# Feed-forward of the last two batches taken as one: 512 moving columns in the gate and up products, in a gated cross-attention block with experts

## The chip, the cores and the metric

The kernel runs on all 8 cores of one Trainium2 chip. Each core takes 4 of the 32 batches and needs nothing from the others. Its engines are TensorE (PE in the profile, with its weight loads as PEld), VectorE (DVE), ScalarE (ACT), GpSimd (POOL) and SyncE (SP), which issues every DMA here. The metric is the device time of the slowest core in microseconds. Three runs of the kernel before took 174.69, 176.49 and 193.62 us, median 176.49.

## The reference

For each batch of 256 rows of 256 features:

```python
x = x + tanh(g_xattn) * attention(layernorm(x), ctx)   # 16 heads of 16, 77 keys a batch
x = x + tanh(g_ffn) * ffn(layernorm(x))

def ffn(x):
    shared = (silu(x @ shared_gate) * (x @ shared_up)) @ shared_down       # width 256
    probs = softmax(x @ router); keep the 2 largest of 8 as coef, others 0
    gate, up = x @ experts_gate[e], x @ experts_up[e]                       # 8 experts, width 128
    routed = sum over e of coef[e] * ((silu(gate) * up) @ experts_down[e])
    return routed + shared
```

All experts are computed for all rows and weighted afterwards, so the feed-forward is 10 chunks of 128 hidden features for a batch: 2 of the shared part and 8 experts. Everything is float32.

## The kernel before

**Products in parts.** A float32 operand `v` of the feed-forward and of the scores is held as a rounded part `hi` and a rest `lo = v - hi`, both in a faster float format. A product is then three matmuls, hi by hi, lo by hi and hi by lo (`PARTS`). The rest has to be made by an engine: ACT writes `hi` (a cast), then DVE or POOL writes `lo` (a subtraction).

**A batch of attention.** `norm` (ACT), `turn_x` (transposes on PE), `x_out`, `queries`, eight steps of `scores`, `maxima` (DVE) and `exps` (ACT) through the two banks of `ps_s`, `turn_p` and `probs_out`, `attend`, `normalise`, `turn_o`, `attended_out`, `out_proj`, `residual`. `keys_spread` (POOL) lays the keys of a batch out for the scores. Then the second norm: `norm2_stats` (DVE), `inv_std2` (POOL), `norm2` (ACT), `turn_x2` (PE), `x2_hi` (ACT, L606), `x2_lo` (DVE, L783), which leave `x2T`.

**A batch of feed-forward.** `route` gives the router's logits, `top2` and `coefs` (DVE, L787 to L824) the two coefficients of a row, `turn_coefs` (PE) turns them, `coefs_out` (ACT) takes them out, and SP writes them to DRAM and reads them back spread over all partitions (`spread_coefs`, L268 and L277). For each chunk `m`: `gate_up` (12 matmuls of 256 moving columns into one of the two banks of `ps_gu`), `gate_tanh` (ACT), `gate` (DVE, or POOL for chunks 3, 6 and 9), `hidden` (DVE, L838), `weighted` (POOL, L967, for experts), `hidden_hi` (ACT, L638), `hidden_lo` (POOL, L972), `down` (6 matmuls of 256 columns, accumulated over the chunks in `ps_d`). Three hidden buffers (`HBUF`) are in turn, so `hidden` of chunk n waits for `hidden_lo` of chunk n - 3. `add_up` adds the result to `x1`, and `store` sends it out.

**Weights.** The feed-forward weights come in six pieces. For each, `weights_hi` (ACT, L648) casts and `weights_lo` (DVE L858 for piece 0, POOL L977 for the others) subtracts. `gate_up(0, 0)` waits for pieces 0 and 1.

**Order.** Each engine's instructions stand in a list written out by hand at the end of its block (PE behind `keep_warm(70)`), and semaphores tie them together. An engine takes its list strictly in order: an instruction that waits holds up all behind it. Work of several batches is mixed, so that matmuls of the feed-forward of one batch fill the time in which the attention of the next one waits for ACT, DVE and POOL. The last chunk of batch 3 is `column_of(3, 9)`, a shared one, since the shared chunks go last there.

Of the kernel before, what the change touches and what calls it, by code (L numbers as in the profile page):

```python
# [20 lines left out]
P = 128  # L21
# [28 lines left out]
HBUF = 3  # L50

# [11 lines left out]
def column_of(b, m):  # L63
    return (m + NSH) % NCH if b == B - 1 else m


def lo_on_dve(n_ch):
    return n_ch >= NCH * B - NSH


def gate_on_pool(n_ch):
    return n_ch < NCH * (B - 1) and n_ch % NCH in POOL_GATES


def build(nc, x, ctx_in, consts_in, bo_in, wq_in, wk_in, wv_in, wo_in, wr_in, wg_in, wu_in, wd_in, out):
    with ExitStack() as ctx:
# [50 lines left out]
        vn = sb("vn", [LK, HPM, KD, B, VC])  # L127
# [13 lines left out]
        x2T = sb("x2T", [P, 2, 2, KD, S], F32R)  # L141
# [17 lines left out]
        hf = sb("hf", [P, HBUF, S])  # L159
        h2 = sb("h2", [P, HBUF, 2, S], F32R)  # L160

# [11 lines left out]
        def d_cols(b, t):  # L173
            return ps_s[:, 0, 0:D] if b == B - 1 and t else ps_d[:, t * D:(t + 1) * D]

        def p_bank(c):
# [18 lines left out]
         f_exp, f_sum, f_inv, f_hot, f_sel, f_cf, f_gu, f_thp, f_th, f_sg_dve, f_sg_pool, f_h, f_hc, f_hhi, f_hlo, f_hlo_dve, f_y, f_ylast, f_acc,  # L195
         f_cTp, f_cT, c_out, st_out) = sems(
            "f_stat f_mv f_eps f_rstd f_xh f_xTp f_xThi f_xTlo f_lgp f_lg f_top f_topi f_topf f_sub "
            "f_exp f_sum f_inv f_hot f_sel f_cf f_gu f_thp f_th f_sg_dve f_sg_pool f_h f_hc f_hhi f_hlo f_hlo_dve f_y f_ylast f_acc "
            "f_cTp f_cT c_out st_out")
        l_coef = sems("l_coef0 l_coef1")  # L200

# [28 lines left out]
        def _(sp):  # L230
# [63 lines left out]
            sp.wait_ge(st_out, 16 * (B - 1 + TPB))  # L294

        @block.tensor
        def _(pe):
# [134 lines left out]
            def route(b):  # L432
# [15 lines left out]
            def gate_up(b, m):  # L448
# [12 lines left out]
                c = column_of(b, m)  # L461
                for w2, at in ((wg, 0), (wu, S)):
                    n = 0
                    for k in range(KD):
                        for a, w in PARTS:
                            last = mm(ps_gu[:, n_ch % 2, at:at + S], w2[:, w, k, c * P:(c + 1) * P], x2T[:, b % 2, a, k],  # L466
                                      start=(n == 0), stop=(n == 3 * KD - 1))
                            n += 1
# [8 lines left out]
            def down(b, m):  # L477
# [3 lines left out]
                pe.wait_ge(*halved(n_ch))  # L481
# [4 lines left out]
                if m == 0 and b == B - 1:  # L486
                    pe.wait_ge(a_exp, NSTEP * B)
                for t in range(TPB):
                    for n, (a, w) in enumerate(PARTS):
                        last = mm(d_cols(b, t), h2[:, n_ch % HBUF, a, t * P:(t + 1) * P], wd[:, w, column_of(b, m)],  # L490
                                  start=(m == 0 and n == 0 and (t == 0 or b == B - 1)), stop=(m == NCH - 1 and n == 2),
                                  skip_group_check=True)
                    if n_ch == NCH * B - 1:
                        last.then_inc(f_ylast, 1)
                if n_ch < NCH * B - 1:
                    last.then_inc(f_y, 1)

            keep_warm(70); keys(0); keys(1); keys(2); turn_x(0); values(0); values(1); queries(0); keys(3)
            scores(0, 0); scores(0, 1); bias_through_wo(); scores(0, 2); scores(0, 3); turn_p(0, 0, 0); turn_x(1)
            scores(0, 4); turn_p(0, 0, 1); scores(0, 5); turn_p(0, 0, 2); queries(1); scores(0, 6); scores(0, 7)  # L500
            attend(0, 0); scores(1, 0); turn_p(0, 1, 0); turn_p(0, 1, 1); turn_p(0, 1, 2); scores(1, 1)
# [546 lines left out]
```

## Time and profile before

| | us |
|---|---|
| runs | 174.69, 176.49, 193.62 |
| the profiled execution's own time | 175.91 |
| its span, core 0, the slowest | 173.8 |
| the spans of the 8 cores | 171.7 to 173.8 |
| busy in core 0: PE, PEld | 162.7, 154.2 |
| busy in core 0: DVE, ACT, POOL | 97.1, 100.1, 111.0 |

The span goes from the first to the last instruction of a core; the execution's own time is 2.1 us more. Matmuls overlap in the profile: each is shown for about 280 ns, though one starts every 110 to 140 ns, so their rate is read from the start of one group to the start of the next, or from a row of the chain, which counts the overlap once. The chain of waits is followed back from the last instruction, and each piece of it names what held the end back at that point.

### The profile page before, as it was taken

Reading aid. Unit: us, or ns where it says so; the run is one execution under the profiler, and the core shown is the slowest. Engines: PE = TensorE matmul, PEld = TensorE weight load, DVE = VectorE, ACT = ScalarE, POOL = GpSimd, SP = SyncE. Lnnn points to the kernel's source line nnn. Section 1 sums busy time; section 2 is a strip of 40 time slices with the busy share of each in tenths; the row PEclk is TensorE's granted clock in tenths of the full one; section 3 lists DMA queues with packets and bytes.
Section 4 is the critical chain, followed back from the end, with each engine's and each line's share of the span. In section 5 each row is a group of like instructions: output and inputs, shape, how many; then the busy total and the mean of one; then the engine's idle time right before and its main releaser. Section 6 shows DMA issues by size and latency. Waiting matters only on the chain.

```text
span 173.8 us, 3749 instructions; the slowest of 8 cores (171.7 to 173.8 us)
## 1 busy us (share of the span) xinstructions
PE 162.7 (94%) x1266; PEld 154.2 (89%) x1266; DVE 97.1 (56%) x298; ACT 100.1 (58%) x298; POOL 111.0 (64%) x142
## 2 busy tenths in 40 slices
PE   7797797887999999999999999999999999999993
PEld 7674595676898999999999999999999999999992
DVE  1176578919477396458476547267646462353352
ACT  2268999977926498695485655834416515333440
POOL 8566266978993358897861974434518747688540
PEclk9999999969999999999999999999999999999999
DMA  4897168400000610000421000000071000710001
GB/s 94 209 329 268 38 140 283 167 4 0 0 0 0 196 53 0 6 2 0 138 109 50 10 0 4 2 4 0 2 247 60 0 0 2 245 60 4 0 0 60
DMA packets 6109, 12.11 MB, mean 70 GB/s; under 512 B 709, under 2 KB 3916, under 8 KB 5580
## 3 DMA queue, kind: packets, MB, share of 16 engines
q1 hardware_dynamic: 6092, 11.89, 22.0%
q8 instruction: 10, 0.16, 0.4%
q14 instruction: 7, 0.06, 0.1%
HBM read 10.47 MB, written 1.08 MB: 66 GB/s over the span
## 4 chain that ended last, share of the span: by engine, by line
PE 77%; ACT 8%; DVE 7%; DMA 3%; issue 3%; SPq 1%; DVEq 0%; ACTq 0%
PE ps_gu L466 32%; PE ps_d L490 14%; PE ps_c L397 7%; PE ps_c L416 5%; ACT pr L585 4%; PE ps_s L365 3%; DMA wk<-in_wk 3%; PE ps_a L336 3%; PE ps_c L384 2%; PE ps_s L490 2%; PE ps_b L384 2%; ACT qs L575 1%; DVE wg L858 1%; DVE pT L747 1%; PE ps_a L428 1%
## 5 line engine op out<-in xcount | busy, mean ns | idle before, releaser
L972 POOL TENSOR_TENSOR h<-hf,h 128x256 fp32r<-128x256 f32 x38 | 27.9, 737 | 14.9 <-ACT h L638 14.7
L466 PE MATMUL ps_gu<-x2T,wg 128*128 128x256 f32 x240 | 36.5, 287 | 0.3 <-issue 0.3
L466 PE MATMUL ps_gu<-x2T,wu 128*128 128x256 f32 x240 | 35.3, 282 | 0.0
L585 ACT ACTIVATE pr<-ps_s,mx 128x77 f32<-128x77 f32 x128 | 30.8, 337 | 7.7 <-DVE mx L737 7.3
L466 PEld LDWEIGHTS ps_gu<-x2T,wg 128*128 128x128 f32 x240 | 31.4, 188 | 0.6 <-issue 0.5
L466 PEld LDWEIGHTS ps_gu<-x2T,wu 128*128 128x128 f32 x240 | 31.6, 188 | 0.0
L490 PE MATMUL ps_d<-wd,h 128*128 128x256 f32 x210 | 31.4, 286 | 0.0
L967 POOL TENSOR_TENSOR hf<-hf,ffn_whole 128x256 f32<-128x256 f32 x32 | 23.4, 735 | 9.1 <-DVE hf L838 7.0
L623 ACT ACTIVATE ffn_whole<-ps_gu 128x256 f32<-128x256 f32 x31 | 11.9, 384 | 28.9 <-PE ps_gu L466 28.8
L490 PEld LDWEIGHTS ps_d<-wd,h 128*128 128x128 f32 x210 | 27.5, 189 | 0.1
L950 POOL TENSOR_TENSOR kbd<-kt,consts 128x616 fp32r<-128x616 f32 x16 | 19.5, 1223 | 10.1 <-PE ps_s L365 5.4
L830 DVE SCALAR_TENSOR_TENSOR ffn_whole<-ffn_whole,ps_gu 128x256 f32<-128x256 f32 x31 | 13.0, 418 | 21.0 <-ACT ffn_whole L623 21.0
L838 DVE TENSOR_TENSOR hf<-ps_gu,ffn_whole 128x256 f32<-128x256 f32 x40 | 16.8, 422 | 11.5 <-POOL ffn_whole L959 9.8
L397 PE MATMUL ps_c<-vbd,pT 128*128 128x136 f32 (+1 forms) x160 | 20.1, 279 | 1.4 <-DVE pT L747 1.4
L397 PEld LDWEIGHTS ps_c<-vbd,pT 128*128 128x128 f32 (+1 forms) x160 | 19.2, 188 | 1.9 <-DVE pT L747 1.9
L737 DVE TENSOR_REDUCE mx<-ps_s 128x4 f32<-128x308 f32 x32 | 15.0, 473 | 7.4 <-PE ps_s L365 6.9
L638 ACT CAST h<-hf 128x256 fp32r<-128x256 f32 x40 | 16.1, 406 | 5.2 <-PE ps_s L490 2.4
L365 PE MATMUL ps_s<-kbd,qs 128*128 128x308 f32 x64 | 15.6, 339 | 2.0 <-ACT pr L585 1.3
L959 POOL TENSOR_TENSOR ffn_whole<-ffn_whole 128x256 f32<-128x256 f32 x9 | 6.6, 731 | 12.8 <-ACT ffn_whole L628 12.6
L365 PEld LDWEIGHTS ps_s<-kbd,qs 128*128 128x128 f32 x64 | 10.1, 193 | 4.5 <-DVE qs L730 3.0
L730 DVE SCALAR_TENSOR_TENSOR qs<-ps_a,consts,qs 64x256 fp32r<-64x256 f32 x16 | 7.7, 483 | 6.0 <-ACT qs L575 5.5
L416 PE MATMUL ps_c<-wo,oT 128*128 128x256 f32 x32 | 9.3, 442 | 0.8 <-ACT oT L600 0.8
(110 smaller groups left out, 242.5 us busy)
## 6 DMA issues: line engine op xcount, KB each, us to landing
ffn_whole<-coef_scratch SPq DMA_DIRECT2D x4, 1024.0 KB, 5.9
ffn_whole<-in_wg SPq DMA_DIRECT2D x2, 640.0 KB, 7.1
ffn_whole<-in_wu SPq DMA_DIRECT2D x2, 640.0 KB, 8.6
ffn_whole<-in_wd SPq DMA_DIRECT2D x2, 640.0 KB, 10.0
x<-in_x SPq DMA_DIRECT2D x4, 256.0 KB, 3.2
out<-x SPq DMA_DIRECT2D x3, 256.0 KB, 2.2
wk<-in_wk SPq DMA_DIRECT2D x1, 256.0 KB, 5.6
wq<-in_wq SPq DMA_DIRECT2D x1, 256.0 KB, 6.2
```

What stands on the lines that cost most here:

```text
L365: last = mm(ps_s[:, s % 2, 0:HALF], qs[:, g, t * P:(t + 1) * P], kbd[:, n, g], start=(n == 0), stop=(n == 1))
L397: last = mm(ps_c[:, m * VW:(m + 1) * VW], pT[0:rows, t, at], vbd[0:rows, i, :, m, b], start=(i == 0), stop=(i == NB - 1))
L416: last = mm(ps_c[:, t * D:(t + 1) * D], oT[:, m, t * P:(t + 1) * P], wo[:, m], start=(m == 0), stop=(m == KD - 1))
L466: last = mm(ps_gu[:, n_ch % 2, at:at + S], w2[:, w, k, c * P:(c + 1) * P], x2T[:, b % 2, a, k], start=(n == 0), stop=(n == 3 * KD - 1))
L490: last = mm(d_cols(b, t), h2[:, n_ch % HBUF, a, t * P:(t + 1) * P], wd[:, w, column_of(b, m)], start=(m == 0 and n == 0 and (t == 0 or b = ...
L585: last = nc.scalar.activation(pr[:, t, m, at:at + LK], ps_s[:, s % 2, j * LK:(j + 1) * LK], ACT.Exp, bias=mx[:, s, j:j + 1])
L638: nc.scalar.copy(h2[:, n_ch % HBUF, 0], hf[:, n_ch % HBUF]).then_inc(f_hhi, 1)
L737: V.tensor_reduce(mx[:, s], ps_s[:, s % 2, 0:HALF].rearrange("p (j k) -> p j k", j=HPS), AX.X, ALU.max, negate=True).then_inc(a_mx, 1)
L838: V.tensor_tensor(hf[:, n_ch % HBUF], ps_gu[:, c, S:2 * S], sg[:, c], ALU.mult).then_inc(f_h, 1)
L950: G.tensor_tensor(kbd[:, :, g].rearrange("p n (j k) -> p n j k", j=HG), kt[:, b, :, g].unsqueeze(2).broadcast_to([P, 2, HG, LK]), key_mask ...
L967: G.tensor_tensor(v, v, coef_rows[b % 2][:, column_of(b, m) - NSH], ALU.mult).then_inc(f_hc, 1)
L972: G.tensor_tensor(h2[:, n_ch % HBUF, 1], hf[:, n_ch % HBUF], f32(h2[:, n_ch % HBUF, 0]), ALU.subtract).then_inc(f_hlo, 1)
```

## The change

Batches 0 and 1 go as before. For batches 2 and 3 (`PB` = 2) there are new functions whose names begin with `pair_`. They take the chunk of both batches at once:

- `pair_gate_up(m)`: 12 matmuls of 512 moving columns, 256 of each batch, where there were 24 of 256. Gate and up have a bank each, in `ps_s` for even chunks and `ps_gu` for odd ones, so it can't begin before the scores of batch 3 are done.
- `pair_tanh`, `pair_sig`, `pair_hidden`: one instruction of 512 columns for two of 256. The gate never goes to POOL here.
- `pair_weighted`, `pair_hi`, `pair_lo`, `pair_down`: one for each batch, as before, `pair_down` also apart for each half of the rows. Five buffers (`PBUF`) are in turn, which lie in tiles of the attention that are free by then (`pr`, `pT`, `vbd`). The sums lie in four banks.
- The chunks go in the order shared, 8 experts, shared. The rest of the last one is made by DVE.

`x2T` has a third room, since the turned rows of batch 3 don't take the place of those of batch 1.

All five lists are written anew, those of the attention and of batches 0 and 1 too. `values_zero` on POOL, which stood first, stands behind `inv_std1(0)`.

```diff
+PB = B - 2
+PBUF = 5
-def column_of(b, m):
-    return (m + NSH) % NCH if b == B - 1 else m
+def column_of(m):
+    return (0, *range(NSH, NCH), 1)[m]
...
-        x2T = sb("x2T", [P, 2, 2, KD, S], F32R)
+        x2T = sb("x2T", [P, PB + 1, 2, KD, S], F32R)
...
+        def pair_bank(m, up):
+            return (ps_gu if m % 2 else ps_s)[:, up]
...
+            def pair_gate_up(m):
+                if m == 0:
+                    for b in (PB, PB + 1):
+                        pe.wait_ge(f_xThi, b + 1)
+                        pe.wait_ge(f_xTlo, b + 1)
+                    pe.wait_ge(a_exp, NSTEP * B)
+                elif m == 1:
+                    pe.wait_ge(f_h, NCH * PB)
+                else:
+                    pe.wait_ge(p_h, m - 1)
+                cols = slice(column_of(m) * P, (column_of(m) + 1) * P)
+                for up, (w2, done) in enumerate(((wg, p_gate), (wu, p_up))):
+                    n = 0
+                    for k in range(KD):
+                        for a, w in PARTS:
+                            last = mm(pair_bank(m, up).rearrange("p (b s) -> p b s", b=2), w2[:, w, k, cols], x2T[:, x2_room(PB)::x2_room(PB + 1) - x2_room(PB), a, k],
+                                      start=(n == 0), stop=(n == 3 * KD - 1))
+                            n += 1
+                    last.then_inc(done, 1)
+
+            def pair_down(b, m, t):
+                h = pair_h2[:, m % PBUF, b - PB].bitcast(F32R)
+                pe.wait_ge(p_hhi[b - PB], m + 1)
+                pe.wait_ge(*pair_halved(b, m))
...
+                for n, (a, w) in enumerate(PARTS):
+                    last = mm(d_cols(b, t), h[:, a, t * P:(t + 1) * P], wd[:, w, column_of(m)],
+                              start=(m == 0 and n == 0), stop=(m == NCH - 1 and n == 2))
+                last.then_inc(p_y[b - PB], 1)
...
+            def pair_hidden(m):
+                dve.wait_ge(p_sg, m + 1)
+                dve.wait_ge(p_up, m + 1)
+                if m >= PBUF:
+                    for b in (PB, PB + 1):
+                        dve.wait_ge(*pair_halved(b, m - PBUF))
+                V.tensor_tensor(pair_hf[:, m % PBUF].rearrange("p b s -> p (b s)"), pair_bank(m, 1), pair_sg[:, m % 2], ALU.mult
+                                ).then_inc(p_h, 1)
...
+            down(1, 5); gate_up(1, 9); turn_x2(3); down(1, 6); down(1, 7); down(1, 8); route(3); pair_gate_up(0)
+            pair_gate_up(1); down(1, 9); turn_coefs(3); pair_gate_up(2); pair_gate_up(3); pair_gate_up(4)
...
```

**The first 50 us, ACT.** From the copy of the transposed probabilities (`pT`) on, up to the copy of the attended values of batch 0 (`oT`); `wg`, `wu` and `wd` are weight casts, `qs` the queries, `pr` the exponentials, `xh` the norm. Before:

```order
L594 COPY pT<-ps_b 128x512
L648 CAST wu<-ffn_whole 128x2x640
L575 ACTIVATE qs<-ps_a,consts 64x256
L648 CAST wd<-ffn_whole 128x1280
L585 ACTIVATE pr<-ps_s,mx 128x77 x8
L551 ACTIVATE xh<-x,shift,rstd 128x256 x2
L600 COPY oT<-ps_b 128x512
```

And now:

```order
L648 COPY pT<-ps_b 128x512
L639 ACTIVATE pr<-ps_s,mx 128x77 x4
L717 CAST wg<-ffn_whole 128x2x640
L639 ACTIVATE pr<-ps_s,mx 128x77 x4
L629 ACTIVATE qs<-ps_a,consts 64x256
L654 COPY oT<-ps_b 128x512
L717 CAST wu<-ffn_whole 128x2x640
```

Three weight casts stood ahead of that copy, one of them further up in the list, and one stands there now; the norm of batch 2 has also gone behind it.

**The middle, PE, right behind `route(1)`.** `ps_s` are scores, `ps_d` is `down`, `vbd` is `attend`, and `coef` is `turn_coefs(1)`. Before:

```order
L365 MATMUL ps_s<-kbd,qs 128x308 x2
L490 MATMUL ps_d<-wd,h 128x256 x6
L365 MATMUL ps_s<-kbd,qs 128x308 x2
L490 MATMUL ps_d<-wd,h 128x256 x6
L397 MATMUL ps_c<-vbd,pT 128x136 x10
L474 MATMUL ps_a<-consts,coef 8x128 x2
```

And now:

```order
L417 MATMUL ps_c<-vbd,pT 128x136 x10
L494 MATMUL ps_a<-consts,coef 8x128 x2
L404 MATMUL ps_b<-consts,pr 128x128 x4
L385 MATMUL ps_s<-kbd,qs 128x308 x4
L340 MATMUL ps_a<-consts,xh 128x128 x4
```

The two scores and two `down` have gone from between `route(1)` and the turning of the coefficients that come out of it.

**The end, PE, right behind `route(3)`.** `ps_gu` and `ps_s` with `x2T` are gate and up, `wd` is `down`. Before:

```order
L490 MATMUL ps_d<-wd,h 128x256 x12
L466 MATMUL ps_gu<-x2T,wg 128x256 x6
L466 MATMUL ps_gu<-x2T,wu 128x256 x6
L466 MATMUL ps_gu<-x2T,wg 128x256 x6
L466 MATMUL ps_gu<-x2T,wu 128x256 x6
L474 MATMUL ps_a<-consts,coef 8x128 x2
```

And now:

```order
L529 MATMUL ps_s<-x2T,wg 128x512 x6
L529 MATMUL ps_s<-x2T,wu 128x512 x6
L529 MATMUL ps_gu<-x2T,wg 128x512 x6
L529 MATMUL ps_gu<-x2T,wu 128x512 x6
L508 MATMUL ps_d<-wd,h 128x256 x6
L494 MATMUL ps_a<-consts,coef 8x128 x2
```

Before, eight chunks of gate and up of batch 2 were done by `route(3)`; now all chunks of batches 2 and 3 come behind it.

## Rows read from the trace of the kernel before

**Rows 1.** The cores: span, mean granted TensorE clock.

```profile
core 0: 173.8 us, clock 0.990
core 7: 173.0 us, clock 1.000
```

**Rows 2.** The page's 40 slices of the span: tenths busy, tenths of the clock.

```profile
PE   7797797887999999999999999999999999999993
PEclk9999999969999999999999999999999999999999
```

**Rows 3.** The page: shares of the chain that ended last, by engine.

```profile
PE 77%; ACT 8%; DVE 7%; DMA 3%; issue 3%; SPq 1%; DVEq 0%; ACTq 0%
```

**Rows 4.** Stretches of core 0: busy us and count by engine, granted clock, DMA.

```profile
7.90:46.30 38.40, 32.50 (x187) 26.07 (x187) 25.72 (x66) 32.12 (x94) 26.74 (x26) 0.96 0.45 144
46.30:134.00 87.70, 87.34 (x702) 85.68 (x703) 52.86 (x170) 51.64 (x165) 54.13 (x75) 1.00 0.13 41
134.00:170.80 36.80, 36.80 (x310) 36.71 (x309) 16.66 (x54) 13.96 (x40) 24.02 (x34) 1.00 0.13 43
```

**Rows 5.** The same view for POOL alone: busy us, count, clock, DMA.

```profile
56.40:134.00 77.60, 46.65 (x68) 1.00 0.14 46
```

**Rows 6.** The chain of waits from 46 us on: start, us, what held.

```profile
79.58 2.32 PE ps_c L397 x20
...
103.59 0.56 PE ps_s L365 x4
...
118.00 2.87 PE ps_gu L466 x24
...
126.74 1.73 PE ps_c L416 x8
```

**Rows 7.** The timeline of PE: start, us, instructions, idle before and its releaser.

```profile
35.29 3.62 PE L416 MATMUL ps_c<-wo,oT 128*128 128x256 f32 x8 [0.76 <-ACT oT L600]
...
46.26 0.94 PE L466 MATMUL ps_gu<-x2T,wg 128*128 128x256 f32 x6 [0.32 <-issue]
```

**Rows 8.** One microsecond of core 0, columns as in rows 4.

```profile
36.00:37.00 1.00, 1.00 (x4) 0.72 (x4) 0.00 (x0) 1.00 (x6) 1.00 (x1) 0.50 0.00 0
```

**Rows 9.** The timeline of ACT, columns as in rows 7.

```profile
28.36 1.27 ACT L648 CAST wu<-ffn_whole 128x1280 fp32r<-128x1280 f32 x1
...
33.66 1.10 ACT L551 ACTIVATE xh<-x,shift,rstd 128x256 f32<-128x256 f32 x2
34.64 0.59 ACT L600 COPY oT<-ps_b 128x512 f32<-128x512 f32 x1
...
132.23 1.09 ACT L560 ACTIVATE x2h<-x,shift,rstd 128x256 f32<-128x256 f32 x2
```

**Rows 10.** The timeline of POOL.

```profile
0.74 4.63 POOL L941 MEMSET vbd<- 128x5440 f32 x1 [0.29 <-POOLq L1040]
...
31.00 4.15 POOL L977 TENSOR_TENSOR wu<-ffn_whole,wu 128x1280 fp32r<-128x1280 f32 x1
35.11 2.90 POOL L977 TENSOR_TENSOR wd<-ffn_whole,wd 128x1280 fp32r<-128x1280 f32 x1
...
152.84 1.45 POOL L967 TENSOR_TENSOR hf<-hf,ffn_whole 128x256 f32<-128x256 f32 x2 [0.46 <-DMA ffn_whole<-coef_scratch]
```

**Rows 11.** The timeline of DVE.

```profile
30.32 2.07 DVE L858 TENSOR_TENSOR wg<-ffn_whole,wg 128x1280 fp32r<-128x1280 f32 x1
...
77.52 0.19 DVE L790 TENSOR_REDUCE lg<-ps_a 128x16 f32<-128x32 f32 x1 [1.90 <-PE ps_a L444]
...
79.81 0.53 DVE L824 TENSOR_TENSOR coef<-ex,einv 128x16 f32<-128x16 f32 x1
...
128.50 0.75 DVE L766 SCALAR_TENSOR_TENSOR x<-ps_c,gains,x 128x512 f32<-128x512 f32 x1 [2.31 <-PE ps_c L416]
```

**Rows 12.** The timeline of SP: start, us of issue, what.

```profile
145.53 0.28 SPq L268 DMA_DIRECT2D coef_scratch<-coefT  x1
```

**Rows 13.** One tile's instructions: duration ns min, median, max.

```profile
L783 DVE TENSOR_TENSOR x2T<-ps_a,x2T x4: 680/682/691, 45.5 to 137.3; 128x512 fp32r<-128x512 f32 x4
```

More of the change, by code:

```diff
@@ L492, in down @@
                                   skip_group_check=True)
[L493 to L500, printed above, removed]
@@ L501, in _ @@
-            attend(0, 0); scores(1, 0); turn_p(0, 1, 0); turn_p(0, 1, 1); turn_p(0, 1, 2); scores(1, 1)
-            attend(0, 1); scores(1, 2); turn_o(0); scores(1, 3); out_proj(0); scores(1, 4); turn_p(1, 0, 0)
-            scores(1, 5); turn_p(1, 0, 1); turn_p(1, 0, 2); attend(1, 0); turn_x2(0); scores(1, 6); scores(1, 7)
-            turn_p(1, 1, 0); gate_up(0, 0); gate_up(0, 1); turn_p(1, 1, 1); turn_p(1, 1, 2); route(0)
-            gate_up(0, 2); attend(1, 1); turn_coefs(0); down(0, 0); turn_x(2); gate_up(0, 3); queries(2)
@@ new lines, in _ @@
+            scores(1, 5); turn_p(1, 0, 2); attend(1, 0); turn_x2(0); scores(1, 6); turn_p(1, 1, 0); scores(1, 7)
+            gate_up(0, 0); route(0); gate_up(0, 1); turn_p(1, 1, 1); turn_p(1, 1, 2); gate_up(0, 2); turn_coefs(0)
+            attend(1, 1); turn_x(2); gate_up(0, 3); turn_o(1); queries(2); gate_up(0, 4); down(0, 0); scores(2, 0)
+            gate_up(0, 5); scores(2, 1); out_proj(1); gate_up(0, 6); scores(2, 2); down(0, 1); scores(2, 3)
+            down(0, 2); turn_p(2, 0, 0); down(0, 3); scores(2, 4); gate_up(0, 7); scores(2, 5); turn_p(2, 0, 1)
@@ new lines, in _ @@
+            turn_x2(1); turn_p(2, 0, 2); gate_up(0, 8); down(0, 4); gate_up(0, 9); route(1); attend(2, 0)
+            turn_coefs(1); turn_p(2, 1, 0); scores(2, 6); scores(2, 7); turn_x(3); gate_up(1, 0); down(0, 5)
+            gate_up(1, 1); turn_p(2, 1, 1); turn_p(2, 1, 2); queries(3); down(0, 6); attend(2, 1); gate_up(1, 2)
+            scores(3, 0); down(0, 7); scores(3, 1); down(0, 8); turn_o(2); down(0, 9); scores(3, 2); gate_up(1, 3)
+            scores(3, 3); out_proj(2); scores(3, 4); turn_p(3, 0, 0); gate_up(1, 4); down(1, 0); scores(3, 5)
@@ L902, in _ @@
[L902 to L905 removed]
+            norm_stats(0); x_out(0); norm_stats(1); keys_lo(0); ones(); bv_spread(); queries_lo(0, 0)
@@ L995, in _ @@
[L995 to L998 removed]
+            inv_std1(0); values_zero(); keys_spread(0, 0); inv_std1(1); keys_spread(0, 1); keys_spread(0, 2)
```

298 lines of the change are left out of this document (165 added, 133 removed).

## The prediction

> **What bounds the kernel now.** I read the cores first. Core 0 is the slowest at 173.8 us and the only one whose mean granted clock is under 1; core 7 has 173.0 at full clock [rows 1]. The slices of the page then show two stages: up to about 46 us PE is busy 7 or 8 tenths, with one slice at a clock of 6 tenths, and from there it is at 9 to the end [rows 2]. The stretches say the same in numbers. From 7.90 to 46.30 PE is idle for 5.9 of 38.4 us while ACT is busy for 32.1; from 46.30 to 170.80 it is idle for 0.4 us [rows 4]. PE has 77% of the chain that ended last [rows 3]. So behind 46 us time is PE's work, and only less of it, or a new wait, changes the end. Ahead of 46 us PE waits for chains through ACT, DVE and POOL, and the order decides. The last 3.0 us are the last addition and its store.
>
> The profiled execution took 175.91 us, 2.1 more than its span. It lies 0.6 below the median of the runs shown, 176.49. A measurement here tells about 2% from no change, so faster means under 173.0 and slower over 180.0.
>
> **PE's rates.** A group of the chain counts time without overlap [rows 6]: 24 matmuls of 256 columns in 2.87 us are 0.120 each, 4 of 308 in 0.56 are 0.140, 20 of 136 in 2.32 are 0.116. Between 256 and 308 columns the price rises by 0.40 ns a column; under 256 it hardly falls.
>
> **Part 1, 512 columns.** 240 matmuls of 256 columns become 120 of 512. With 0.40 ns a column, one of 512 costs 120 + 256 x 0.40 = 222 ns. Rounding of 0.01 us in the row of 308 moves that by some 10 ns, and 308 columns at one column for each cycle of 2.4 GHz would cost 21.7 ns more than 256, which gives 227. I take 227: 120 x (240 - 227) = 1.6 us saved. The other end is a price in proportion to columns: nothing saved. By the low reading of 222 it is 2.2. PE has nothing else at that time, so the saving is on the path.
> The Trainium skill (TensorE: Matmul & The Clock Gate, Back-to-back issue gap) gives columns divided by 2.4 plus 2.5 ns for a warm matmul. By that rule the 12 pairs of a chunk would save 2.5 ns each, 0.3 us in all, and the sum would end 1.3 later. The row disagrees: 256 columns take 120 ns, not 109, so there is more than 2.5 ns that a wider matmul could share.
>
> **Part 2, the clock.** Between 36 and 37 us core 0 was granted 0.50, the lower level of 1.2 GHz [rows 8], after PE had waited again and again. Its first output projection took 3.62 us [rows 7], where a later one takes 1.73 [rows 6]. That is up to 1.9 us on core 0. Core 7 without it is 0.8 below, and a dip can come back on any core. I count -0.8, between 0 and -1.9.
>
> **Part 3, the first 46 us.** Now ACT has one weight cast (1.27 us) instead of three ahead of the copy of the attended values, and the norm of batch 2 (1.10) goes behind it too: 2 x 1.27 + 1.10 = 3.6 us less on ACT before 34.64 [rows 9]. DVE's rest of the weights, 2.07 us [rows 11], goes behind the normalising that the copy needs. If ACT alone were the bound the copy came 3.6 us earlier. It isn't: the spread of the values by DMA and the matmuls between them stand as before. Against it, the zeroing of `vbd`, 4.63 us of POOL at the very start [rows 10], now stands behind `inv_std1(0)` and ahead of the first `keys_spread`. In the worst case all 4.6 are waited for; but the first scores need the queries as well, and PE has keys, values and queries to do meanwhile. I take 2.0 gained, nearer to the ACT end, since two of its chains (casts and DVE's rest) move the right way. Ends: -3.6 and +4.6.
> POOL's first rest of the weights took 4.15 us and the next, of the same size, 2.90 [rows 10]; the 1.25 more fall where DVE's rest of the weights ran too, 30.32 to 32.39 [rows 11]. In the new order they needn't meet. The Trainium skill (SBUF — State Buffer, Who interferes with whom) says that a DVE instruction with two inputs in SBUF contends with a GpSimd one that reads there, and by that, the rows agree.
>
> **Part 4, the middle.** A chunk is 12 + 6 matmuls at 0.12, 2.16 us. Before, eight gate and up products of batch 2 ran ahead of `route(3)`. Now PE's work behind `turn_x2(3)` is 20 chunks less the 1.6, four `down` of batch 1 (2.9), eight small matmuls of routing (0.9) and two transposes (about 0.1): 45.5 us, where it was 36.8 [rows 4]. So about 9 us of work no longer fill the waits of the attention of batch 3. Where it shows:
> - From the router's logits to the coefficients DVE takes from 77.52 to 80.34, 2.8 us [rows 11]. Behind `route(1)` PE now has only `attend`, 2.3 us: 0.5 waited. Behind `route(2)` it has the projection and one `down`, 1.73 + 0.72: 0.4.
> - `residual(3)` stands behind `coefs(2)` on DVE. Coefficients end 2.8 - 1.7 = 1.1 us after the projection. From a projection's end (128.47) to the end of the second norm (133.32) it takes 4.85 us [rows 6, 9, 11], so `turn_x2(3)` is ready 5.95 behind the projection; PE's work between is 5.2 and the 0.4 waited: 0.35 short.
> - `down` of chunks 7 and 8 of batch 1 wait for POOL, which does `inv_std2(3)` first: 0.5, by my estimate from its 0.73 us an instruction [rows 10].
> - Scores of batches 2 and 3, whose exponentials queue on ACT between tanhs and casts: 0.75, an estimate.
>
> Together +2.5. The low end is 0, as before. The high end: POOL worked 46.7 of the 77.6 us up to 134 [rows 5] and idled 31. If that idle time stays, the stretch can't shrink by the 9 us, and the end is 9 late.
>
> **Part 5, the pairs.** What hides each step: tanh of 512 at about 0.59, as ACT's copy of that width [rows 9], and two DVE operations of 0.68 [rows 13] make 2.0 us against 2.7 of a pair of products; there are two sets of banks. The coefficients of batch 3 go out and come back from 145.53 to 152.84 [rows 10, 12], 7.3 us, with the turn and the copy 7.9. PE has five pairs of products and three `down` by then, 14.7 us, and needs 7.9 + 2.6 for weighting, cast and rest: 4.2 spare. POOL has 32 instructions of 0.73 left, to 31.3 us; the `down` of the last of them stands 33.3 behind: 2.0 spare. Cost 0. If the coefficients are 4 us late, or POOL 2, PE waits the rest. The tail of 3.0 us is the same: the last sum is of 256 columns and the last store 128 KB.
>
> **Sum.** 173.8 - 0.8 - 1.6 - 2.0 + 2.5 = 171.9 us of span, and 2.1: **174.0**.
>
> **Rivals.**
> - *The middle stays dense* (0.20). The lists are close to what the engines can do, as those of before, which left PE 0.4 us of idle time in 124.5; the first stage gives 2.6. For it: POOL needs only 46.7 of 68 us there. Against it: the shortfalls above. 173.8 - 0.8 - 1.6 - 2.6 + 2.1 = 170.9.
> - *Width saves nothing* (0.10): time goes with columns. 308 columns at 0.140 are less than 256 at 0.120 in proportion, 0.144, which speaks against it, but by 4 ns only. 174.0 + 1.6 = 175.6. The rule of the skill above would end near it.
> - *The dip comes again* (0.12) in the slowest core, as PE still waits before 46 us. It gives back the 0.8, or costs up to 1.9; between them 174.0 + 1.3 = 175.3.
> - *POOL becomes the bound of the middle, slower* (0.12). Its list serves the norms, keys, gates, weights and rests of three batches strictly in order, and three hidden buffers tie DVE to it. It keeps its 31 us of idle time, PE waits in front of `down` and of gate and up between `turn_x(3)` and `turn_x2(3)`. Price 9 - 2.5: 174.0 + 6.5 = 180.5. It decides from the point where POOL idles for more than about 22 us of that stretch; each us over it costs one.
> - The forecast itself: 0.46, its own range 172.4 to 175.6.
>
> **The numbers.** Under 173.0: the dense rival and a fifth of the forecast's own, 0.30. Over 180.0: the POOL rival, 0.12. Between: 0.58. The range from 170.6 to 177.4 leaves out half of the dense rival and the POOL rival, 0.2 or a little more, and takes in width at nothing together with a dip (176.9).
>
> **What would show it.** Groups of 12 `pair_gate_up` matmuls starting 2.72 us apart show part 1, 2.88 that width saves nothing. The first gate and up at 43 to 44 us on core 0 instead of 46.26 [rows 7] shows part 3. Idle time of PE between 50 and 120 us, with DVE's coefficients or ACT's norm as releaser, shows part 4; with POOL as releaser in front of `down`, the slow rival. Idle time of PE behind the first pair, ended by a rest that followed the coefficients' DMA, would say that part 5 was costed too low. PE waiting for `keys_spread` in front of the first scores, for longer than it did for the queries, would make part 3 wrong.

## The result, and the profile after

The changed kernel took 190.83 us (median of 4 executions, 190.42 to 190.95), the kernel before 175.75 in the same session: 1.088 times as long (95% interval 1.074 to 1.102). The prediction, 174.0 with a range up to 177.4, is wrong. The cores show at once that this is not one kernel that became slower everywhere (the profiled execution; span and mean granted clock, as in [rows 1]):

```profile
core 0: 170.6 us, clock 1.000
core 1: 170.7 us, clock 1.000
core 2: 188.8 us, clock 0.841
core 3: 188.9 us, clock 0.841
core 4: 188.6 us, clock 0.841
core 5: 188.6 us, clock 0.842
core 6: 170.7 us, clock 1.000
core 7: 170.9 us, clock 0.999
```

Four cores are **faster** than any core was before (171.7 to 173.8); four, in pairs, are 18 us longer at a lower clock. In the other three executions other pairs were down (2 to 5; 6 and 7; 2 and 3), at least one in each. This number can't be understood without those executions, so they are counted below: the kernel before has them as well, and its 193.62 is counted as one by its time, since the clocks of that execution are not on record.

The page's slices for core 3 show the clock from its fourth slice to its 37th at 8 tenths, with PE as busy as before [rows 2], and the chain is PE at 85% where it was 77% [rows 3]:

```profile
PE   7978988889999999999999999999999999999993
...
PEclk9998888888888888888888888888888888888999
...
PE 85%; DVE 4%; DMA 4%; POOL 2%; SPq 2%; issue 1%; ACT 1%; DVEq 0%; POOLq 0%
```

A slice is 4.7 us, so the fall lies within the third or at its end. The stretches of core 2 say where (busy us and count of PE, PEld, DVE, ACT, POOL, then the granted clock and DMA, as in [rows 4]):

```profile
7.00:12.50 5.50, 4.50 (x23) 3.58 (x24) 2.23 (x9) 2.83 (x7) 4.43 (x2) 1.00 0.93 285
12.50:12.60 0.10, 0.10 (x2) 0.10 (x1) 0.10 (x1) 0.10 (x1) 0.10 (x1) 0.86 0.75 282
12.60:44.00 31.40, 27.48 (x152) 22.80 (x151) 20.96 (x50) 25.30 (x79) 18.40 (x20) 0.81 0.42 134
44.00:124.00 80.00, 79.72 (x556) 78.03 (x555) 43.61 (x137) 47.61 (x149) 49.23 (x62) 0.81 0.10 31
124.00:172.40 48.40, 48.40 (x254) 43.27 (x254) 20.84 (x68) 16.74 (x42) 26.27 (x40) 0.81 0.16 50
...
172.60:188.80 16.20, 13.11 (x98) 12.31 (x96) 5.06 (x10) 2.26 (x7) 6.38 (x10) 1.00 0.10 32
```

The clock falls at 12.5 us and comes back between 172.4 and 172.6, though PE is still busy then. The first product of 512 columns starts at 138.46 us on this core, 126 us after the fall, so the width can't have caused it within this execution.

What the fall costs is read from the same products at either clock. The timeline of PE on core 1 (start, us, instructions):

```profile
125.87 1.56 PE L529 MATMUL ps_s<-x2T,wu 128*128 128x512 f32 x6
127.27 1.56 PE L529 MATMUL ps_gu<-x2T,wg 128*128 128x512 f32 x6
128.67 1.56 PE L529 MATMUL ps_gu<-x2T,wu 128*128 128x512 f32 x6
```

And on core 2:

```profile
140.13 1.75 PE L529 MATMUL ps_s<-x2T,wu 128*128 128x512 f32 x6
141.71 1.75 PE L529 MATMUL ps_gu<-x2T,wg 128*128 128x512 f32 x6
143.28 1.75 PE L529 MATMUL ps_gu<-x2T,wu 128*128 128x512 f32 x6
```

Six take 1.40 us at 1.00 (233 ns each) and 1.575 at 0.81 (262 ns). Taken for all of PE's work in 160 us at the lower clock, that loses, as an estimate, 160 x (1 - 1.40 / 1.575) = 17.8 us; the cores differ by 18.2. So the whole loss is the clock, and core 1 shows the change itself. Core 1 of the kernel before, the same columns as above:

```profile
34.00:44.00 10.00, 8.14 (x55) 6.95 (x54) 5.81 (x19) 9.10 (x27) 9.75 (x9) 1.00 0.01 2
44.00:124.00 80.00, 79.42 (x641) 77.83 (x642) 49.06 (x159) 48.41 (x156) 50.73 (x67) 1.00 0.08 31
124.00:171.90 47.90, 45.08 (x372) 44.62 (x370) 21.63 (x67) 17.49 (x50) 27.52 (x41) 1.00 0.18 62
```

And core 1 of the changed one:

```profile
44.00:124.00 80.00, 79.84 (x639) 78.29 (x639) 48.03 (x164) 51.36 (x161) 55.38 (x72) 1.00 0.13 44
124.00:170.70 46.70, 43.75 (x253) 38.03 (x252) 19.83 (x47) 13.78 (x33) 25.39 (x36) 1.00 0.12 40
```

From 44 to 124 us PE is idle for 0.16 us where it was 0.58, and behind 124 only the tail of 3.0 us is left.

### The profile page after: what moved, and what is told of

The parts are those of the page before. It is cut to its first block, busy times and chain, and to the rows that moved or that the text cites. A ratio compares the mean times of both kernels' runs of the same rounds, so it can differ in the third digit from the quotient of the medians.

```text
span 188.9 us, 3465 instructions; the slowest of 8 cores (170.6 to 188.9 us)
## 1 busy us (share of the span) xinstructions
PE 179.5 (95%) x1146; PEld 166.2 (88%) x1146; DVE 94.2 (50%) x281; ACT 96.9 (51%) x282; POOL 106.7 (56%) x139
## 4 chain that ended last, share of the span: by engine, by line
PE 85%; DVE 4%; DMA 4%; POOL 2%; SPq 2%; issue 1%; ACT 1%; DVEq 0%; POOLq 0%
PE ps_gu L486 17%; PE ps_c L417 12%; PE ps_d L508 8%; PE ps_s L529 8%; PE ps_gu L529 8%; PE ps_c L436 5%; PE ps_s L385 4%; DMA x<-in_x 4%; PE ps_a L356 3%; PE ps_b L404 2%; PE ps_c L545 2%; PE ps_d L545 2%; PE ps_b L545 2%; PE ps_a L545 2%; PE ps_c L404 1%; POOL kbd L1026 1%
## 5 line engine op out<-in xcount | busy, mean ns | idle before, releaser
L1048 POOL TENSOR_TENSOR h<-vn_room,h 128x256 fp32r<-128x256 f32 x20 | 14.6, 731 | 16.6 <-ACT h L692 16.6
L486 PE MATMUL ps_gu<-x2T,wg 128*128 128x256 f32 x120 | 20.9, 317 | 0.3 <-issue 0.3
L508 PE MATMUL ps_d<-wd,h 128*128 128x256 f32 x120 | 20.1, 313 | 0.0
L486 PE MATMUL ps_gu<-x2T,wu 128*128 128x256 f32 x120 | 19.4, 305 | 0.0
L1061 POOL TENSOR_TENSOR vbd<-pT,vbd 128x256 fp32r<-128x256 f32 x18 | 13.0, 740 | 10.6 <-ACT vbd L707 10.5
L486 PEld LDWEIGHTS ps_gu<-x2T,wg 128*128 128x128 f32 x120 | 18.1, 221 | 0.7 <-issue 0.5
L508 PEld LDWEIGHTS ps_d<-wd,h 128*128 128x128 f32 x120 | 18.0, 221 | 0.3
L486 PEld LDWEIGHTS ps_gu<-x2T,wu 128*128 128x128 f32 x120 | 17.8, 220 | 0.0
L1043 POOL TENSOR_TENSOR vn_room<-vn_room,ffn_whole 128x256 f32<-128x256 f32 x16 | 11.7, 733 | 7.9 <-DVE vn_room L903 7.9
L1056 POOL TENSOR_TENSOR pT<-pT,ffn_whole 128x256 f32<-128x256 f32 x16 | 11.5, 736 | 4.0 <-DMA ffn_whole<-coef_scratch 2.2
```

What stands on the lines that cost most here:

```text
L1043: G.tensor_tensor(v, v, coef_rows[b % 2][:, m - NSH], ALU.mult).then_inc(f_hc, 1)
L1048: G.tensor_tensor(h2[:, n_ch % HBUF, 1], hf[:, n_ch % HBUF], f32(h2[:, n_ch % HBUF, 0]), ALU.subtract).then_inc(f_hlo, 1)
L1061: G.tensor_tensor(h[:, 1].bitcast(F32R), pair_hf[:, m % PBUF, b - PB], h[:, 0], ALU.subtract).then_inc(p_hlo[b - PB], 1)
```

## The experiments

**What was asked.** Theory C: the loss is the fall of the clock alone; the rest of the change gains. Open was then whether the kernel brings the fall on, and by what. An execution is called *down* here if a pair of its cores had a mean clock under 0.9; all pairs that fell were 0-1, 2-3, 4-5 or 6-7. The runs lay on six chips, and only kernels on one chip can be compared, so this is the table to read (down of all, and the median of the executions that were not; the changed kernel itself ran on A, B and F only):

| chip | kernel | down | others, us |
|---|---|---|---|
| A | changed | 4 of 4 | none |
| A | before | 1 of 4 | 175.0 |
| B | after_again (changed) | 7 of 8 | 172.2 |
| B | pairs_256 | 5 of 5 | none |
| B | front_of_before | 2 of 6 | 172.7 |
| B | before_new_front | 4 of 7 | 178.8 |
| B | before | 0 of 11 | 175.7 |
| C | zero_first | 8 of 8 | none |
| C | front_again | 0 of 6 | 172.8 |
| C | tensor_old_front | 0 of 6 | 179.0 |
| C | warm_35 | 0 of 12 | 175.0 |
| C | before | 0 of 17 | 175.7 |
| D | warm_55 | 5 of 7 | 173.6 |
| D | queries_later | 3 of 7 | 173.6 |
| D | old_front_warm_60 | 1 of 12 | 174.3 |
| D | old_front_warm_80 | 0 of 6 | 173.3 |
| D | before | 1 of 17 | 175.8 |
| E | key_first | 0 of 6 | 172.9 |
| E | three_keys_first | 2 of 12 | 174.1 |
| E | front_third | 0 of 6 | 172.9 |
| E | before | 3 of 17 | 175.4 |
| F | after_third (changed) | 0 of 6 | 172.4 |
| F | key_first_again | 0 of 6 | 173.1 |
| F | warm_80 | 0 of 6 | 172.8 |
| F | before | 0 of 11 | 175.7 |

### The changed kernel again: after_again

> The changed kernel itself, once more. Its cores with a granted clock of 1.00 needed 169.6 to 171.5 us in the first four executions, the cores of one or two pairs at 0.84 some 188.9. Theory C (the clock): the loss lies in the pairs at 0.84 alone; if the kernel brings it on, again every execution or nearly every one ends at 190 to 191 us, with undisturbed cores at 170 to 171. Rival chance (the clock falls on any kernel now and then, and the first four were unlucky): some executions end at 172.5 to 173.5 us, about as often as the kernel before escapes. Rival work (the changed kernel is slow by itself): undisturbed cores over 173 us, which the first trace speaks against already.

7 of 8 executions ended at 189.8 to 190.7 us, one at 172.16. The 42 cores at full clock needed 170.2 us on average, those of the kernel before on this chip 172.1. Both rivals fall: most executions are down while none of the kernel before's 11 is, and the changed kernel by itself is the faster.

### The front: front_of_before, front_again, front_third, before_new_front

The first of these kernels takes TensorE's front, shown here, and those of the other three engines back; `before_new_front` does the reverse to the kernel before.

```diff
-            keep_warm(70); turn_x(0); keys(0); values(0); queries(0); values(1); keys(1); scores(0, 0); keys(2)
-            keys(3); scores(0, 1); bias_through_wo(); scores(0, 2); turn_x(1); turn_p(0, 0, 0); scores(0, 3)
...
+            keep_warm(70); keys(0); keys(1); keys(2); turn_x(0); values(0); values(1); queries(0); keys(3)
+            scores(0, 0); scores(0, 1); bias_through_wo(); scores(0, 2); scores(0, 3); turn_p(0, 0, 0); turn_x(1)
```

> The changed kernel with the orders of the kernel before on all four engines up to scores(0, 7) (about the first 20 us); all behind it, the pairs too, as changed. Theory C-front (the fall of the clock at about 12.5 us hangs on what TensorE and the others do ahead of it): the pairs of cores at 0.84 become rare again and the time is 172 to 174 us. Theory C-rest (it hangs on something further back, or on the program as a whole): still 190 to 191 us. On undisturbed cores: the new front was worth 0 to 0.5 us, so 170 to 172 us either way.

> The kernel before with the changed kernel's orders up to scores(0, 7) on all four engines, and nothing else of the change. Theory C-front: 190 to 193 us in most executions, with pairs of cores at 0.84. Theory C-rest: 174 to 176 us like the kernel before. Undisturbed cores 171.5 to 173 us.

With the old front 2 of 6 were down and the others took 172.6 to 172.8; the kernel before with the new front was down in 4 of 7, where it had been in 0 of 11. Both go the way of C-front, the first less far than it said, and the rest of the change may have a part too: with the old front 2 of 6 are down, in the kernel before 0 of 11. The pairs that fell in `front_of_before` had mean clocks of 0.823 to 0.850, where those of the changed kernel had 0.838 to 0.842; by an estimate from these means and spans they stayed at 0.81 for 150 to 180 us, not 160. `before_new_front` also missed its 171.5 to 173 us for the other cores, which needed 175.8 on average: all but one of them had a stretch at 0.50, 1.2 GHz, which the old front of that kernel has only now and then. Stretches of core 3:

```profile
30.00:36.00 6.00, 3.56 (x28) 3.20 (x28) 5.87 (x7) 3.44 (x11) 6.00 (x2) 1.00 0.31 105
36.00:40.00 4.00, 3.24 (x11) 2.42 (x10) 0.68 (x2) 3.89 (x12) 0.91 (x1) 0.67 0.01 4
```

PE stood idle for 2.4 of the 6 us ahead of it. The old front was timed twice more:

> front_of_before once more, for the count: the changed kernel with the orders of the kernel before on all engines up to scores(0, 7). It had 4 of 6 executions at 172.6 to 172.8 us and 2 at 192.5 to 192.8. The share of the latter between 1 and 4 in 8 if it lies between the kernel before (1 of 15) and the changed one (11 of 12); median 172.7 us, undisturbed cores 169.6 to 171.

> front_of_before a third time, for the count of falls and the time against the kernel before: 172.6 to 173.0 us median, ratio 0.983 to 0.987; 0 to 2 of some 8 executions at 192.5 us.

172.79 and 172.87 us, none down in 12. Over three chips the kernel is at 0.984, 0.986 and 0.986 of the kernel before (intervals from 0.979 to 0.990), with 2 of 18 executions down.

### The width: pairs_256

```diff
-                    n = 0
-                    for k in range(KD):
-                        for a, w in PARTS:
-                            last = mm(pair_bank(m, up).rearrange("p (b s) -> p b s", b=2), w2[:, w, k, cols],
...
+                    for b in (PB, PB + 1):
+                        n = 0
+                        for k in range(KD):
+                            for a, w in PARTS:
+                                last = mm(pair_bank(m, up)[:, (b - PB) * S:(b - PB + 1) * S], w2[:, w, k, cols],
```

> The changed kernel with each 512-column product of the pair stage made as two of 256 columns (batch 2, then batch 3), in the same order. On undisturbed cores 20 x 6 matmuls of 233 ns become 240 of 119.7 ns: +0.8 us, so 170.5 to 172.3 us. Theory C says nothing of the width, since the clock falls at 12.5 us and the first such product comes at 124 us: the same share of executions at 190 us or more. Rival (the wide products load the chip and the state is carried from one execution into the next): the 0.84 pairs go away.

The timeline of PE on core 0, at full clock:

```profile
125.55 1.60 PE L530 MATMUL ps_s<-x2T,wu 128*128 128x256 f32 x12
126.99 1.60 PE L530 MATMUL ps_gu<-x2T,wg 128*128 128x256 f32 x12
128.43 1.61 PE L530 MATMUL ps_gu<-x2T,wu 128*128 128x256 f32 x12
```

Twelve in 1.44 us against six in 1.40: 0.04 us in each of the 20 groups, 0.8 in all, and the cores at full clock need 171.1 us on average against 170.2. All 5 executions were down: with no gate or up product of 512 columns left the falls stay. The rival, a load of the wide products carried from one execution into the next, is out.

### One engine, one call: zero_first, tensor_old_front

```diff
-            inv_std1(0); values_zero(); keys_spread(0, 0); inv_std1(1); ...
+            values_zero(); inv_std1(0); keys_spread(0, 0); inv_std1(1); ...
```

> The changed kernel with one call moved: values_zero() (the clearing of vbd, 4.6 us) first on POOL again, ahead of inv_std1(0), as in the kernel before. So POOL is free between 8 and 11.5 us, when TensorE runs the first dense FP32 products. Theory overlap (the fall of the clock at 12.3 to 12.7 us comes from POOL's clearing lying beside those products): pairs of cores at 0.84 in 2 of 6 executions or fewer, as in front_of_before, median 172 to 174 us. Rival TensorE order (it is what TensorE itself runs from 7.8 us on): still nearly every execution at 190 us or more. Undisturbed cores 170 to 171.5 us.

8 of 8 down: POOL's clearing beside the dense products is not it. Cores at full clock needed 170.7 us, those of the changed kernel 170.2 on chip B, while those of the kernel before are alike on both chips (172.1): clearing early gains nothing.

> The changed kernel with the order of the kernel before on TensorE alone up to scores(0, 7): keys(0), keys(1), keys(2) ahead of turn_x(0), values(1) ahead of queries(0), and so on; the other engines keep the changed order, POOL's clearing at 7 to 11.6 us included. Theory TensorE order: pairs at 0.84 in a third of the executions or fewer, median 172 to 175 us. Theory overlap: nearly every execution still at 190 us or more.

0 of 6 down, on the chip where `zero_first` was down in 8 of 8. The two differ in TensorE's order and in the place of the clearing; `front_again`, with the clearing first and the old order on all engines, had none either. So on this chip the falls go with TensorE's order in the front, and none came with the old one, wherever the clearing stood. The time was 179.0 us, not 172 to 175. On core 3 the scores now wait for keys that POOL spreads later, and behind the waits the clock is at 0.50. That begins at about 18 us on this core, later than the falls do (12.3 to 12.9 us), so it isn't what kept them away. Stretches of core 3:

```profile
14.00:18.00 4.00, 1.45 (x7) 1.14 (x8) 2.78 (x7) 3.92 (x12) 2.60 (x4) 0.98 0.56 202
18.00:22.00 4.00, 2.77 (x11) 2.10 (x10) 1.81 (x4) 2.45 (x10) 1.43 (x2) 0.50 0.13 36
```

The longest of PE's waits in core 3 from 14 to 26 us (us in total, times, longest):

```profile
PE ps_s L385 <- POOL kbd L1026: 3.8, 2, 2.6
```

### The products ahead of the first data: warm_35, warm_55, old_front_warm_60, old_front_warm_80

```diff
-            keep_warm(70); turn_x(0); ...
+            keep_warm(35); turn_x(0); ...
```

and 55; 60 and 80 with the old front on all engines.

> The changed kernel with 35 instead of 70 of the small bf16 products that TensorE runs ahead of the first data, so that it stands idle from about 4 us to 7.8 us. If the fall at 12.5 us is set off by all that TensorE did since the start, it comes later or not at all, and the median is 172 to 176 us (the front may cost 1 to 2 us more where the clock is at 0.50 after the idle time). If only the dense products from 7.8 us on count, the share of executions at 190 us or more stays as it is.

0 of 12 down, 175.0 us. From 8 to 11 us, just where keys, values and queries run, the clock was at 0.51, by the stretches of core 1:

```profile
4.00:8.00 4.00, 1.39 (x14) 1.22 (x12) 0.43 (x4) 1.10 (x2) 3.22 (x5) 0.94 0.92 240
8.00:11.00 3.00, 3.00 (x9) 1.88 (x8) 1.74 (x7) 0.71 (x2) 2.58 (x1) 0.51 0.93 282
11.00:14.00 3.00, 3.00 (x15) 2.37 (x14) 1.38 (x5) 1.76 (x5) 2.39 (x5) 1.00 0.98 306
```

So this doesn't tell fewer products from a slower dense stretch. The next ones do, in part:

> The changed kernel with 55 of the 70 small bf16 products ahead of the first data, so that TensorE stands idle some 1.5 us before turn_x(0) at 7.8 us. With 35 the pairs at 0.84 were gone (0 of 12 executions) at the price of a stretch at 0.50 and 175.0 us. Theory amount (the fall of the clock grows likelier with what TensorE ran at full clock before the first dense FP32 products): clearly fewer falls than the 11 of 12 with 70, and if the clock stays at 1.00 through the pause, 172.2 to 173 us. Rival step (only the products from 7.8 us on at full clock count): as long as the clock is at 1.00 at 7.8 us, most executions are at 190 us or more.

> front_of_before (the orders of the kernel before up to scores(0, 7), the rest as changed) with 60 of the 70 small products. It had 2 of 12 executions at 192.5 us, the others at 172.6 to 173.0. Theory amount: none or one at 192 us and 172.6 to 173.2 us, since the pause before keys(0) is about 1 us. Rival step: 1 or 2 in 8 again. If the pause lets the clock go to 0.50, 174 to 176 us.

> front_of_before with 80 of these products in place of 70, so that TensorE has no pause ahead of keys(0) and keys(0) starts up to 0.5 us later. Theory amount: more executions at 190 us or more than 2 in 12, a third or more. Rival step: 1 or 2 in 8, the others at 172.8 to 173.5 us.

5 of 7, 1 of 12 and 0 of 6. With 55 the clock mostly stayed at 1.00 and the falls stayed too; 80 with the old front brought none. Theory amount had asked for clearly fewer falls with 55 and for more with 80, and both speak against it, by small numbers. Shortened to 60 the light products only cost: 174.3 us, with stretches at 0.50 in 6 of the 11 executions that were not down.

### Within TensorE's front: queries_later, key_first, three_keys_first

```diff
-            ... values(0); queries(0); values(1); keys(1); ...
+            ... values(0); values(1); queries(0); keys(1); ...
```

> The changed kernel with one exchange on TensorE: values(1) ahead of queries(0), as in the kernel before, the one other difference of the dense stretch from 8.8 to 12.4 us; keys(1) and all else stay. Theory order (queries(0) so early, ahead of values(1), sets off the fall): few executions at 190 us. Rival (the order within the dense stretch is nothing, its start at turn_x(0) and what follows it are): as before, 9 in 10 at 190 us. Undisturbed cores 170.3 to 171.5 us, as the first scores may come up to 0.9 us later.

3 of 7 down, beside 5 of 7 for `warm_55`: fewer than in the changed kernel on chips A and B, but it doesn't tell the two apart on its own chip. Inconclusive.

```diff
-            keep_warm(70); turn_x(0); keys(0); values(0); ...
+            keep_warm(70); keys(0); turn_x(0); values(0); ...
```

> The changed kernel with keys(0) ahead of turn_x(0) on TensorE, so that it lies in the pause before 7.8 us; all else as changed. Theory step (the dense stretch that starts anew with turn_x(0) at 7.8 us sets off the fall): the share of executions at 190 us or more sinks from 24 of 25 to a half or less. Theory queries (queries(0) ahead of values(1) is what counts, as queries_later hints with 3 of 7): it stays at 8 of 10 or more. Undisturbed cores 170 to 171 us.

> The changed kernel with keys(0), keys(1) and keys(2) ahead of turn_x(0), as the kernel before has them, but queries(0) still ahead of values(1). TensorE's stretch up to queries(0) is then that of the old front less one values product. Theory step: falls in a quarter of the executions or fewer. Theory queries: 8 of 10 or more at 190 us. Undisturbed cores 170 to 172 us, since turn_x(0) comes up to 1 us later.

0 of 6 (172.9 us) and 2 of 12 (174.1). I had taken this for the answer, but the changed kernel had not run on that chip. Hence the last three:

> The changed kernel a third time, on the chip of the two runs beside it. If the order of TensorE's front decides: 9 of 10 executions at 190 to 191 us, as on the chips before. If it was the chip on which key_first ran that did not fall: no link with the kernel, a share between that of key_first_again and of the earlier runs.

> The changed kernel with keys(0) ahead of turn_x(0), once more. If the order decides: 172.5 to 173.0 us and 0 or 1 execution of 6 or more at 190 us. Rival (its 6 of 6 was luck or the chip): half or more at 190 us.

> The changed kernel with 80 in place of 70 of the small bf16 products, which fill the pause of 0.5 to 0.9 us ahead of turn_x(0); the FP32 products keep their order. Theory pause: few or no executions at 190 us, 172.5 to 173.2 us. Theory stretch (what counts is the order turn_x(0), keys(0), values(0), queries(0) without a pause in it): 8 of 10 or more at 190 us.

None down in 18, the changed kernel itself among them: 172.42 us, 0.985 times the kernel before (0.980 to 0.990). So the chip has its part, and for `key_first` nothing is shown. (Against the kernel before 0.985 is clear of noise by its interval, but within the 2% that the prediction calls no change.) Yet the fall is there on this chip also, only short. Stretches of core 1 of `warm_80`:

```profile
12.00:13.00 1.00, 0.57 (x3) 0.08 (x1) 0.87 (x2) 0.95 (x3) 1.00 (x2) 1.00 0.96 325
13.00:14.00 1.00, 0.91 (x5) 0.78 (x6) 0.62 (x2) 0.97 (x3) 0.92 (x3) 0.97 1.04 364
14.00:16.00 2.00, 1.19 (x5) 0.64 (x4) 1.47 (x4) 1.98 (x8) 1.92 (x4) 0.81 0.91 308
16.00:18.00 2.00, 2.00 (x13) 1.72 (x12) 1.78 (x5) 1.86 (x7) 1.13 (x2) 0.81 0.27 82
18.00:20.00 2.00, 1.79 (x12) 1.51 (x12) 1.59 (x5) 1.54 (x6) 0.98 (x2) 0.97 0.13 35
```

The same 0.81, from 13.8 us on, for some 4.5 us where it was 160 on chip A; core 1's span is 170.3 us, so no cost is seen. In two of the six executions of `after_third` a pair had a mean clock of 0.992, and one of its cores needed 172.0 and 171.7 us, 1.5 more than the others, while its partner needed 170.3 and 170.7.

Nor is the short fall bound to the front. Core 0 of `key_first_again` was at 1.00 there and fell far behind it, beside core 1:

```profile
139.00:140.00 1.00, 1.00 (x8) 0.96 (x7) 0.78 (x2) 0.00 (x0) 0.34 (x1) 0.84 0.00 0
140.00:144.00 4.00, 4.00 (x18) 3.43 (x17) 0.55 (x1) 2.01 (x5) 4.00 (x7) 0.81 0.00 0
144.00:145.00 1.00, 1.00 (x5) 0.83 (x5) 0.83 (x2) 0.00 (x0) 1.00 (x2) 0.92 0.00 0
```

And the kernel before seems to have it on this chip too: in all 11 of its executions there at least one pair has a mean clock of 0.993 to 0.996 on both cores, in none on chips B to E. By an estimate 0.996 of 172 us is 3.7 us at 0.81; no trace of it was taken there. So on chip F the short falls don't come from the new order.

**What is settled, and what isn't.** Shown: the loss is the fall of pairs of cores to 0.81 for 160 us; on chip B the changed kernel falls in 7 of 8 executions and the kernel before in 0 of 11; neither the width nor POOL's late clearing is needed for it; on chip C it went with TensorE's order in the front, 8 of 8 against 0 of 6, and chip B points the same way (12 of 13 with the new front and the pairs, 0 of 11 before, 2 of 6 and 4 of 7 for the two exchanges). The kernel before falls by itself as well, 3 of 17 on chip E with the same 0.84 and 189 us, so the order changes the share and isn't the only cause. Open: which of that order's differences does it, and why one chip stays down for 160 us and another for 4.5. That several cores start their dense products together would be a natural cause, but no record here lines up the cores in time, so it is only a guess.

## Why the prediction was wrong

The step that failed is one that isn't there. The sum has a term for the clock at 0.50, and none for a fall at 0.81; no rival holds it. That such executions exist was to be seen: one of the three runs of the kernel before took 193.62 us, 17 above the median, and the prediction puts it at nothing without a reason. A change that takes the front's order apart on all four engines could alter how often that happens, though no row said that it would be nearly every time on two chips. The ends of the range were made of terms worth 1 to 6 us, and none reached 190.

The rest of the sum can be set against the cores and executions that were not down.

**Part 1, width: mis-sized.** -1.6 with 227 ns for a product of 512; it is 233, so 0.8. The price drawn from 256 and 308 columns was 6 ns too low, within the rounding that the part names. By the rule cited there (the Trainium skill, TensorE: Matmul & The Clock Gate, Back-to-back issue gap) a pair saves 2.5 ns; measured are 240 - 233 = 7, between the rule and my 13.

**Part 2, the dip to 0.50: right.** -0.8; on chip B the cores of the kernel before with a dip needed 173.7 us and the others 172.1, so 1.6 for a core. Its 8 executions with one took 175.8 us (median), the 3 without 174.5 to 174.9, so about 0.9 of the time. The changed kernel had none in its 12 executions on chips A and B. PE is busy for 8.76 of the 10 us from 34 to 44 us (core 1), where it was 8.14.

**Part 3, the front: mis-sized.** -2.0, measured -0.7. The first gate and up of a core closes the front, by PE's timelines:

```profile
43.99 0.95 PE L466 MATMUL ps_gu<-x2T,wg 128*128 128x256 f32 x6 [0.31 <-issue]
45.18 0.94 PE L466 MATMUL ps_gu<-x2T,wg 128*128 128x256 f32 x6 [0.33 <-issue]
43.67 0.94 PE L486 MATMUL ps_gu<-x2T,wg 128*128 128x256 f32 x6 [0.31 <-issue]
44.01 0.95 PE L486 MATMUL ps_gu<-x2T,wg 128*128 128x256 f32 x6 [0.30 <-issue]
```

The first two are the earliest and the latest of the seven cores of the kernel before that had no dip (2 and 7), the last two those of the four undisturbed cores of the changed kernel (0 and 1); the averages are 44.57 and 43.86. The six undisturbed cores of `after_again`, on chip B, average 43.49. Core 0 does come at 43.67, where the prediction wanted 43 to 44 instead of 46.26 as the sign of this part, but up to 1.9 us of that are the dip: the sign couldn't tell the two parts apart. The end at which the first scores wait came true, in small. On core 1 they stand at 14.16 us before and 14.15 now, but they waited for the queries before and wait for the spread keys now, and a second time behind it:

```profile
14.16 1.15 PE L365 MATMUL ps_s<-kbd,qs 128*128 128x308 f32 x4 [0.55 <-DVE qs L730]
...
14.15 0.53 PE L385 MATMUL ps_s<-kbd,qs 128*128 128x308 f32 x2 [0.81 <-POOL kbd L1026]
...
16.67 0.53 PE L385 MATMUL ps_s<-kbd,qs 128*128 128x308 f32 x2 [0.95 <-POOL kbd L1026]
```

POOL's first rest of the weights and DVE's no longer meet, as the prediction had it: 36.01 to 38.92 us and 34.37 to 35.86 on core 1, and they take 2.91 and 1.49 us where rows 10 and 11 have 4.15 and 2.07.

But the ACT chain, from which I had nearly all of the gain, is not the bound. In ACT's timeline of core 1 `attended_out` starts after a wait for PE:

```profile
34.06 0.59 ACT L654 COPY oT<-ps_b 128x512 f32<-128x512 f32 x1 [1.55 <-PE ps_b L426]
```

It starts 0.1 earlier than core 1's before (34.16). `turn_o` itself comes 0.4 later (33.37, before 32.98), since `attend(0, 1)` does (29.96, before 29.34). Relief on one engine passed to the next chain.

**Part 4, the middle: +2.5, measured -0.2.** None of the four waits came. From the first gate and up to 124 us PE is idle for 0.15 us on the average of the undisturbed cores, where it was 0.36. The dense rival had this right. The first two shortfalls, 0.5 and 0.4, were sized by coefficients that take DVE 2.8 us; on core 1, behind `route(1)`, they take 2.1, from 75.20 to 77.27 in DVE's timeline:

```profile
75.20 0.19 DVE L855 TENSOR_REDUCE lg<-ps_a 128x16 f32<-128x32 f32 x1 [0.55 <-PE ps_a L464]
...
77.09 0.18 DVE L889 TENSOR_TENSOR coef<-ex,einv 128x16 f32<-128x16 f32 x1
```

PE has `attend` meanwhile, from 75.03 us, and goes on with `turn_coefs` at 77.43 without a wait. Behind `route(2)` it is the same, 2.1 us of DVE against 2.5 of PE (113.94 to 116.47). `residual(3)` follows on DVE at 116.13 us, earlier by as much, and `turn_x2(3)` starts at 120.99 without a wait. The other two were estimates without a row for their wait. POOL, the slow rival's bound, idled for 31.0 us from 56.4 us on and now for 22.4 (to 124 us, core 1), just at the 22 from which that rival says it begins to cost, and PE doesn't wait for it.

**Part 5, the pairs: 0, right.** On core 1 PE is busy without a break from 124.39 us to its end, 43.75 us from 124 on, and the tail is 2.95 us.

Together: the undisturbed cores of the two traces went from 172.3 to 170.7 us on average, 1.6 less, which is about the 0.8, 0.7 and 0.2 above. The undisturbed execution, which goes by its slowest core, went from 175.7 to 172.2 on chip B (one execution) and to 172.4 on chip F, -3.2 to -3.6 us, where the sum had 175.9 - 174.0 = 1.9: the dip adds 0.9, and the cores of the changed kernel lie closer together, by 43.67 to 44.01 at the first gate and up against 43.99 to 45.18. On a chip that doesn't stay down 174.0 is 1.6 too high, inside the range; by what was measured first it is 17 too low.

## What to carry to other kernels

When one run of the old kernel lies 10% off, find out what its cores' clocks were and give it a rival of its own, with its share of executions; a change of order can move that share, here from 1 in 26 to 11 in 18 on the three chips that ran both kernels, while the cores at full clock get faster. Read spans and clocks core by core before explaining a slower median, and compare kernels on one chip only: `key_first` looked like the cure until the changed kernel itself ran clean elsewhere. Here the front of the kernel before with all the rest of the change is the one to keep: 172.8 us, 1.5% under the kernel before, and 2 of 18 executions down; the kernel before had 3 of 45 on the same chips, so that it falls as rarely isn't shown.

## What the runs showed of the hardware

- A third level of the granted clock, 0.81, besides 1.00 and 0.50. It took cores in pairs, began 12.3 to 12.9 us after the start on the ten cores that were down in a trace, and ended after about 160 us. The Trainium skill (TensorE: Matmul & The Clock Gate, Seeing it yourself, the note on the peak-current limiter) tells of 13/16 of the clock for a whole die, once a third core of it has started dense matmuls, for as long as the load lasts. The level agrees with the trace. Whether the start does can't be told, since no record lines up the cores in time. The rest doesn't: cores 0 and 1 stayed at 1.00 through dense products beside 2 and 3 at 0.81, and core 2 was back at 1.00 with 13.1 us of PE work left.
- At 0.81 a product of 512 columns takes 262 ns against 233, 12% more and not 23%; so 160 us cost 18 and not 30.
- Chips differ: the changed kernel was down in 7 of 8 executions on one and in none of 6 on another, where a fall to the same 0.81 lasted about 4.5 us (core 1 of `warm_80`) and could come as late as 139 us (core 0 of `key_first_again`).
